# Value products in halves between key products, and the second tokens' statistics beside the keys

## The chip, the cores and the metric

The kernel runs as one program on one core of a Trainium2 chip. The metric is the device time of one execution in microseconds. Three runs of the kernel before gave a median of 2059.72 us (2059.42 to 2060.37). The core has five engines that work side by side: TensorE (PE in the rows; its weight loads are PEld), VectorE (DVE), ScalarE (ACT), GpSimd (POOL) and SyncE (SP, which here only issues DMA transfers). Each runs its own list of instructions in order and meets the others through semaphores.

## The reference

Two batches of 2048 tokens with 512 features (`x`) pass four blocks, each added to its input and each behind a layer norm. 154 context tokens per batch (`ctx_1024`) feed the two attention blocks:

```python
x = x + _L0_xattn_ref(_layernorm(x), ctx_1024, mask, wq, wk, wv, wo)        # 16 heads of 32, with a mask
x = x + _L0_ffn_ref(_layernorm(x), ...)                                     # two top-32 sparse branches around one weight
x = x + _L1_xattn_ref(_layernorm(x), ctx_1024, ctx_1024, W_Q, b_Q, ...)     # 16 heads, with biases, no mask
x = x + _L1_ffn_ref(_layernorm(x), gate_w, w_gate, w_up, w_down)            # 8 experts, each token to one of them

# an attention block
q, k, v = xn @ wq, ctx @ wk, ctx @ wv
weights = softmax(q k^T * scale + bias)
out = (weights v) @ wo
```

The change touches the two attention blocks only, in the work ahead of their loops.

## The kernel before

The 4096 tokens are cut into 8 groups of four tiles of 128 tokens (`GROUPS`, `GT`). An attention block (`layer` 0 or 1) has two parts.

**Keys and values.** `pe_kv`, `act_kv` and `dve_kv` go through eight units `u`: two batches, four quads of four heads. TensorE makes a unit's keys (line 424, eight matmul instructions in the trace) into one of two PSUM banks. ScalarE copies them out to `kf` (453) and writes their rounded high part into `kh` (457). VectorE writes the low part, `kf` minus `kh`, into `kl` (499). Two rings of two close the loop: TensorE may refill a bank once ScalarE has emptied it (`kT_free`), and ScalarE may refill `kf` once VectorE has made the low part of two units before (`k_split`). Each batch has two value products of 128 by 512: one of keys 0 to 127 behind quad 1 (line 431, `bank[4]`, taken to `va` in line 507 or 509), and one of the last 32 keys, four times over, behind quad 3 (line 437, `bank[5]`, taken to `vb` in 517 or 519). At the end VectorE zeroes the six rows of `vb` that repeat keys of `va`, in four instructions (525), and lets `vb_ready` go. Beside the keys VectorE also takes the statistics of group 0's tokens (`token_stats`, 466 and 469), GpSimd makes their scale from them (`token_scale`, 337 and 339), and VectorE normalises them (477).

**Groups.** Each engine enters once all four have passed `kv_over` (`enter_groups`); TensorE waits for `vb_ready` too. Then `ahead` prepares group 0 in each engine, and `body` runs once per group and prepares the next one between the steps of its own. In `ahead`, TensorE turns the normalised tokens (566), and for each quad makes queries (577) and products of high queries with high keys (591, 594); ScalarE takes the high queries (777), VectorE the low queries (879) and the row maxima of the products (903 and 905 with the mask in layer 0, 907 in layer 1). The maxima and the low queries set TensorE's PSUM banks free again (`qm_free`). Behind quad 0's maxima VectorE takes group 1's statistics, waits for GpSimd's scale, and normalises group 1. GpSimd in its `ahead` makes that scale (`rstd`), adds the output bias to the residual in layer 1 (`bias`, line 349), and splits the output weights `wo` into a high and a low part (372, 374).

**Transfers.** SyncE issues in program order: context, key weights, group 0's tokens, value weights, 16 small context pieces, `wq`, `wo`, eight small loads; then it waits for `kv_over`, and issues the gate weights, the masks and groups 1 and 2 of the tokens.

All buffers are placed by hand, and the order of the work is the order in which the code is written.

Of the kernel before, what the change touches and what calls it, by code (L numbers as in the profile page):

```python
# [22 lines left out]
C = D // P  # L23
# [41 lines left out]
def program(nc, x, ctxT, mask, maskT, wq0, wk0, wv0, wo0, w_ffn, b_ffn, so_cw, so_cb, so_g, so_be, so_lw, so_lb,  # L65
# [6 lines left out]
    with top:  # L72
        sems = {}

        def sem(name):
            if name not in sems:
                sems[name] = top.enter_context(nc.semaphore(name))
            return sems[name]
# [209 lines left out]
        def pool_att_setup(pool, layer):  # L288
# [29 lines left out]
            cp.then_inc(sem("selected"), 1)  # L318
            token_scale(pool, layer, 0)
            pool.sem_inc(sem("kv_over"), 1)  # L320

# [19 lines left out]
        def pool_att(pool, layer):  # L341
# [27 lines left out]
            def ahead(g, b):  # L369
                bias(g)  # L370
                rstd(g + 1)
                pool.tensor_copy(woh[:], wo[:]).then_inc(sem("wo_split"), 1)
                pool.wait_ge(sem("wo_split"), 2 * layer + 1)
                pool.tensor_tensor(wol[:], wo[:], woh[:], ALU.subtract).then_inc(sem("wo_split"), 1)
# [41 lines left out]

        def pe_kv(pe, layer):
            pe.wait_ge(sem("k_in"), (layer + 1) * 32)
            pe.wait_ge(sem("const"), 4)
            for u in range(B * QUADS):  # L420
                b, q = u // QUADS, u % QUADS
                pe.wait_ge(sem("kT_free"), layer * 8 + u + 1)
                for c in range(C):
                    mm = pe.matmul(bank[u % 2][:, 0:KEYS], wk[:, c, P * q:P * q + P], ctx_sb[:, b, c, :],
                                   start=(c == 0), stop=(c == C - 1))
                mm.then_inc(sem("kT_done"), 1)
                if q == 1:
                    pe.wait_ge(sem("wv_in"), (layer + 1) * 16)
                    pe.wait_ge(sem("v_free"), layer * 4 + 2 * b + 2)
                    for c in range(C):  # L430
                        mm = pe.matmul(bank[4][:], ctx_sb[:, b, c, 0:KA], wv[:, c, :], start=(c == 0),
                                       stop=(c == C - 1))
                    mm.then_inc(sem("v_done"), 1)
                if q == 3:
                    pe.wait_ge(sem("v_in"), (layer + 1) * 16 * 4 * C)
                    for c in range(C):
                        mm = pe.matmul(bank[5][:], ctx_b[:, b, c, :], wv[:, c, :], start=(c == 0), stop=(c == C - 1))
                    mm.then_inc(sem("v_done"), 1)
            pe.sem_inc(sem("kv_over"), 1)
# [40 lines left out]
        def dve_kv(dve, layer):  # L480
# [13 lines left out]
            for u in range(B * QUADS):  # L494
# [7 lines left out]
                if u == 0:  # L502
                    token_normalise(dve, layer, 0, False)
                if u % QUADS == 1:
                    dve.wait_ge(sem("v_done"), layer * 4 + 2 * b + 1)
                    if layer == 0:
                        dve.tensor_copy(va[:, b, :], bank[4][:]).then_inc(sem("v_free"), 1)
                    else:
                        dve.tensor_tensor(va[:, b, :], bank[4][:], bv[:], ALU.add).then_inc(sem("v_free"), 1)
                if u % QUADS == 3:  # L510
                    dve.wait_ge(sem("v_done"), layer * 4 + 2 * b + 2)
# [12 lines left out]
            for j in range(4):  # L524
                ms = dve.memset(vb[KB * j:KB * j + DUP, :, :, :], 0.0)
            ms.then_inc(sem("vb_ready"), 1)
# [341 lines left out]
        def dve_att(dve, layer):  # L868
# [56 lines left out]
            def ahead(g, b):  # L925
                for q in range(QUADS):
                    low_queries(g, q)
                    maxima(g, q)
                    if q == 0:
                        stats(g + 1)  # L930
                        normalise(g + 1)
                join_maxima(g)
# [784 lines left out]
        def _(sp):  # L1717
            def load_kv(layer):
                w = (wk0, wv0) if layer == 0 else (wk1, wv1)
                sp.dma_start(ctx_sb[:], ctxT.rearrange("b (p c) k -> p b c k", c=C)).then_inc(sem("k_in"), 16)  # L1720
                sp.dma_start(wk[:], w[0].rearrange("(p c) n -> p c n", c=C)).then_inc(sem("k_in"), 16)
                if layer == 0:
                    sp.dma_start(xr[:, 0:GT, :], x_tiles[:, 0:GT, :]).then_inc(sem("x_in"), 16)
                sp.dma_start(wv[:], w[1].rearrange("(p c) n -> p c n", c=C)).then_inc(sem("wv_in"), 16)
                for c in range(C):
# [16 lines left out]
            for n, (a, b_, g_, be_) in enumerate([(so_cw, so_cb, so_g, so_be), (si_cw, si_cb, si_g, si_be)]):  # L1742
                sp.dma_start(cw[:, n, :], a).then_inc(sem("bn_in"), 16)
                sp.dma_start(cb[:, n:n + 1], b_.rearrange("(p a) -> p a", a=1)).then_inc(sem("bn_in"), 16)
                sp.dma_start(gam[:, n:n + 1], g_.rearrange("(p a) -> p a", a=1)).then_inc(sem("bn_in"), 16)
                sp.dma_start(bet[:, n:n + 1], be_.rearrange("(p a) -> p a", a=1)).then_inc(sem("bn_in"), 16)
            sp.wait_ge(sem("kv_over"), 4)
            sp.wait_ge(sem("gate_zero"), 1)
# [18 lines left out]
            load_masks(0, 0)  # L1767
            load_x(1)
            load_x(2)
# [216 lines left out]
```

## Time and profile before

| what | value |
|---|---|
| median of three runs | 2059.72 us (2059.42 to 2060.37) |
| the profiled execution | 2059.15 us, span of its instructions 2057.4 us |
| busy in the span: PE, DVE, ACT, POOL | 87%, 61%, 40%, 35% |
| first keys and values | from the start to 42.92 us |
| first `ahead` | to about 96 us |
| second keys and values | 1118.9 to 1156.6 us |
| second `ahead` | to about 1198 us |

TensorE is the busiest engine over the whole span, but it is not so in the four stretches of the last lines: there it waits for VectorE. The share over the whole says little about these stretches. A row of the timeline gives the start of an instruction (or of several alike that follow one another, x8), its duration, the engine, the line in the kernel, what it writes and reads, and in brackets how long its engine had stood idle before it and for what.

### The profile page before, as it was taken

How to read it: one execution, taken by the hardware profiler on the slowest of the kernel's cores; microseconds unless marked ns; L12 is line 12 of the kernel's file. 1: busy time of each engine (PE TensorE's matmuls, PEld its weight loads, DVE VectorE, ACT ScalarE, POOL GpSimd, SP SyncE). 2: the span in 40 equal slices, each digit the busy share in tenths (PEclk: the TensorE clock that was granted, in tenths of full speed). 3: DMA queues.
4: the chain of work that ended last, by engine and by line, in shares of the span. 5: the costliest groups of instructions: out<-in, count | busy, mean ns of one | idle time of the engine just before them, and what ended most of it. 6: DMA issues, size and time to landing. Idle time of an engine off the chain costs nothing.

```text
span 2057.4 us, 25965 instructions
## 1 busy us (share of the span) xinstructions
PE 1799.0 (87%) x7070; PEld 941.5 (46%) x7071; DVE 1261.8 (61%) x2693; ACT 826.4 (40%) x1550; POOL 721.6 (35%) x656
## 2 busy tenths in 40 slices
PE   6599999999976589999998689999999987599997
PEld 4245544554443334444444345545555445444443
DVE  5867676767542979999987535544655334633343
ACT  3155445445543854454553233343333442211110
POOL 2155445544443036666667121211212023411111
PEclk9799999999987579999999889999999997599999
DMA  5100110000002199000001000000000007422220
GB/s 173 37 31 7 37 37 32 7 17 10 17 1 84 31 346 339 0 0 0 0 0 41 6 1 1 1 0 1 1 0 0 1 1 287 148 72 77 83 80 28
DMA packets 57215, 104.56 MB, mean 51 GB/s; under 512 B 14382, under 2 KB 18478, under 8 KB 55216
## 3 DMA queue, kind: packets, MB, share of 16 engines
q1 hardware_dynamic: 51456, 86.75, 12.5%
q0 software_dynamic: 5680, 16.85, 2.1%
q8 instruction: 38, 0.62, 0.1%
q14 instruction: 41, 0.34, 0.1%
HBM read 51.60 MB, written 53.82 MB: 51 GB/s over the span
## 4 chain that ended last, share of the span: by engine, by line
PE 64%; DVE 12%; issue 11%; POOL 6%; ACT 4%; DMA 1%; DVEq 0%; ACTq 0%; POOLq 0%; SPq 0%
PE bank L577 10%; PE bank L1590 7%; PE bank L1606 4%; DVE mtmp L903 3%; PE bank L1165 3%; PE bank L665 3%; PE bank L657 3%; PE bank L624 3%; PE bank L661 2%; PE bank L691 2%; PE bank L692 2%; PE bank L701 2%; PE bank L1149 2%; PE bank L1183 2%; PE bank L594 2%
## 5 line engine op out<-in xcount | busy, mean ns | idle before, releaser
L577 PE MATMUL bank<-xnT,wq 128*128 128x512 f32 x512 | 251.1, 625 | 4.2 <-DVE mtmp L903 1.5
L363 POOL TENSOR_TENSOR probs<-probs,mk_a 128x512 f32<-128x512 f32 x128 | 163.1, 1303 | 178.6 <-ACT probs L792 178.5
L577 PEld LDWEIGHTS bank<-xnT,wq 128*128 128x128 f32 x512 | 92.9, 195 | 124.7 <-issue 113.0
L1590 PE MATMUL bank<-w_in,mxT 128*128 x312 | 143.5, 603 | 2.1 <-DVE mxT L1656 2.1
L388 POOL TENSOR_TENSOR rcl<-rc,rch 128x256 fp32r<-128x256 f32 x32 | 23.3, 730 | 343.6 <-ACT rch L858 343.6
L657 PE MATMUL bank<-probs,va 128*32 128x512 f32 x512 | 126.9, 614 | 11.5 <-ACT probs L801 9.8
L879 DVE SCALAR_TENSOR_TENSOR ql<-bank,bq,qh 128x512 fp32r<-128x512 f32 x32 | 24.0, 751 | 180.3 <-ACT qh L777 179.3
L794 ACT ACTIVATE probs<-bank 128x512 f32<-128x512 f32 x160 | 87.8, 597 | 115.2 <-PE bank L630 87.0
L1323 DVE MATCH_REPLACE8 Wk<-m,Wk 128x512 f32<-128x512 f32 x192 | 128.3, 676 | 0.0
L792 ACT ACTIVATE probs<-bank 128x512 f32<-128x512 f32 x160 | 88.3, 596 | 92.9 <-PE bank L630 81.9
L661 PE MATMUL bank<-probs,one_a 128*32 128x512 f32 x512 | 125.2, 614 | 0.0
L1183 PE MATMUL bank<-wf,fxT 128*128 128x512 f32 x256 | 118.4, 606 | 6.2 <-ACT fxT L1228 6.2
L1314 DVE MAX8 m<-Wk 128x8 f32<-128x512 f32 x192 | 122.4, 679 | 0.3
L903 DVE TENSOR_TENSOR mtmp<-bank,mk_t 128x512 f32<-128x512 f32 x160 | 109.2, 682 | 21.0 <-PE bank L591 20.6
L1165 PE MATMUL bank<-wf,fxsT 128*128 128x512 f32 x256 | 120.8, 615 | 1.4 <-ACT fxsT L1212 1.4
L591 PE MATMUL bank<-kh,qh 128*128 128x512 f32 x256 | 82.6, 441 | 44.6 <-ACT qh L777 28.9
L1709 POOL DMA_INDIRECT out_x<-mxn,x_res x39 | 38.4, 984 | 221.4 <-DVE mxn L1670 221.4
L810 ACT ACTIVATE attnT<-bank 64x512 f32<-64x512 f32 x128 | 75.6, 590 | 84.3 <-PE bank L665 82.7
L691 PE MATMUL bank<-wo_high,attn_high 128*128 128x512 f32 x256 | 106.2, 415 | 0.1
L1636 ACT ACTIVATE sg<-bank 128x256 f32<-128x256 f32 x39 | 15.0, 385 | 221.8 <-PE bank L1590 221.8
L692 PE MATMUL bank<-wo_low,attn_high 128*128 128x512 f32 x256 | 101.7, 397 | 0.0
L392 POOL TENSOR_TENSOR attn_low<-attnT,attn_high 128x512 fp32r<-128x512 f32 x64 | 80.8, 1296 | 51.2 <-ACT attn_high L863 51.2
(253 smaller groups left out, 3935.3 us busy)
## 6 DMA issues: line engine op xcount, KB each, us to landing
sorted_tokens<-lb SPq DMA_DIRECT2D x3, 8514.0 KB, 48.5
x_res<-sorted_tokens SPq DMA_DIRECT2D x39, 258.0 KB, 2.7
sorted_tokens<-lb SPq DMA_DIRECT2D x1, 8772.0 KB, 57.7
x_res<-in_x SPq DMA_DIRECT2D x8, 1024.0 KB, 5.3
w_in<-in_w_in SPq DMA_DIRECT2D x8, 1024.0 KB, 15.0
w_down<-in_w_down SPq DMA_DIRECT2D x8, 512.0 KB, 15.5
mk_t<-in_mask SPq DMA_DIRECT2D x8, 308.0 KB, 2.9
wk<-in_wk SPq DMA_DIRECT2D x2, 1024.0 KB, 9.1
```

Of the source, the lines that this page charges most:

```text
L363: pool.tensor_tensor(pr[:, u % 10, :], pr[:, u % 10, :], (mk_a if j < 4 else mk_b)[:], ALU.add)\
L577: mm = pe.matmul(qm(u)[:], wq[:, c, P * q:P * q + P], xnT[:, c, :], start=(c == 0), stop=(c == C - 1), skip_group_check=True)
L657: pe.matmul(o[DH * j:DH * j + DH, :], va[:, b, P * q + DH * j:P * q + DH * j + DH], pr[:, slot + j, :], start=True, stop=False, skip_group ...
L661: pe.matmul(o[to:to + DH, :], one_a[:, q, :], pr[:, slot + j, :], start=(q == 0), stop=False, skip_group_check=True)
L691: pe.matmul(out_bank(t)[:], w, woh[:, q, :], start=(q == 0), stop=False, skip_group_check=True)
L692: pe.matmul(out_bank(t)[:], w, wol[:, q, :], start=False, stop=False, skip_group_check=True)
L903: dve.tensor_tensor(tmp, src, mk, ALU.add).then_inc(sem("qm_free"), 1)
L1165: mm = pe.matmul(bank[6 + t % 2][:], fxsT[:, P * c:P * c + P], wf[:, c, :], start=(c == 0), stop=(c == C - 1))
L1183: mm = pe.matmul(bank[4 + t % 2][:], fxT[:, c, P * t:P * t + P], wf[:, c, :], start=(c == 0), stop=(c == C - 1))
L1314: then(n, dve.max(m8[:, k % 2, n, :], src))
L1323: then(n, dve.match_replace(Wk[:, n, k % 2, :], m8[:, k % 2, n, :], src, GONE))
L1590: mm = pe.matmul(bank[2 + j][:], txT[:, j, P * c:P * c + P], w_in_sb[:, bass.ds(e * (C * D) + c * D, D)], start=(c == 0), stop=(c == C - 1))
```

## The change

- TensorE's four value products are cut into eight halves of two chunks each; half `k` stands behind the keys of unit `k + 1`, and the last half behind the one before it. Each product now waits for its own bank only.
- VectorE takes `va` behind units 2 and 6 (before: 1 and 5), and `vb` behind 4 and 7 (before: 3 and 7).
- The statistics of group 1 move from `ahead` to behind unit 3 of the keys; their scale moves on GpSimd to before its `kv_over`. `ahead` keeps only the normalising. On GpSimd the split of `wo` is then no longer behind that scale.
- The load of group 1's tokens moves from behind `kv_over` to behind the eight small loads; the value weights are loaded ahead of group 0's tokens in layer 0.
- Each of the four zeroing instructions covers half of the columns: those blocks of 32 that were filled.

```diff
@@ pool_att_setup
             token_scale(pool, layer, 0)
+            token_scale(pool, layer, 1)
             pool.sem_inc(sem("kv_over"), 1)
@@ pool_att: ahead
                 bias(g)
-                rstd(g + 1)
+                bias(g + 1)
                 pool.tensor_copy(woh[:], wo[:]).then_inc(sem("wo_split"), 1)
@@ pe_kv
+            def half_value(k):
+
+                v = k // 2
+                b, tail = v // 2, v % 2 == 1
+                if k % 2 == 0:
+                    pe.wait_ge(sem("v_in" if tail else "wv_in"), (layer + 1) * 16 * (4 * C if tail else 1))
+                    pe.wait_ge(sem("v_free"), layer * 4 + v + 1)
+                for c in (0, 1) if k % 2 == 0 else (2, 3):
+                    keys = ctx_b[:, b, c, :] if tail else ctx_sb[:, b, c, 0:KA]
+                    mm = pe.matmul(bank[4 + v % 2][:], keys, wv[:, c, :], start=(c == 0), stop=(c == C - 1),
+                                   skip_group_check=True)
+                if k % 2 == 1:
+                    mm.then_inc(sem("v_done"), 1)
+
@@ pe_kv, in the loop over u
                 mm.then_inc(sem("kT_done"), 1)
-                if q == 1:
-                    pe.wait_ge(sem("wv_in"), (layer + 1) * 16)
-                    pe.wait_ge(sem("v_free"), layer * 4 + 2 * b + 2)
-                    for c in range(C):
-                        mm = pe.matmul(bank[4][:], ctx_sb[:, b, c, 0:KA], wv[:, c, :], start=(c == 0),
-                                       stop=(c == C - 1))
-                    mm.then_inc(sem("v_done"), 1)
-                if q == 3:
-                    pe.wait_ge(sem("v_in"), (layer + 1) * 16 * 4 * C)
-                    for c in range(C):
-                        mm = pe.matmul(bank[5][:], ctx_b[:, b, c, :], wv[:, c, :], start=(c == 0), stop=(c == C - 1))
-                    mm.then_inc(sem("v_done"), 1)
+                if u >= 1:
+                    half_value(u - 1)
+            half_value(2 * QUADS - 1)
             pe.sem_inc(sem("kv_over"), 1)
@@ dve_kv
                 if u == 0:
                     token_normalise(dve, layer, 0, False)
-                if u % QUADS == 1:
+                if u == 3:
+                    token_stats(dve, layer, 1)
+                if u in (2, 6):
                     dve.wait_ge(sem("v_done"), layer * 4 + 2 * b + 1)
...
-                if u % QUADS == 3:
+                if u in (4, 7):
+                    b = u // 7
                     dve.wait_ge(sem("v_done"), layer * 4 + 2 * b + 2)
...
             for j in range(4):
-                ms = dve.memset(vb[KB * j:KB * j + DUP, :, :, :], 0.0)
+                halves = vb[KB * j:KB * j + DUP, :, :, :].rearrange("p b q (h r n) -> p (b q) h r n", h=2, r=2)
+                ms = dve.memset(halves[:, :, :, j % 2, :], 0.0)
             ms.then_inc(sem("vb_ready"), 1)
@@ dve_att: ahead
                     if q == 0:
-                        stats(g + 1)
                         normalise(g + 1)
@@ block.sync: load_kv
                 sp.dma_start(wk[:], w[0].rearrange("(p c) n -> p c n", c=C)).then_inc(sem("k_in"), 16)
+                sp.dma_start(wv[:], w[1].rearrange("(p c) n -> p c n", c=C)).then_inc(sem("wv_in"), 16)
                 if layer == 0:
                     sp.dma_start(xr[:, 0:GT, :], x_tiles[:, 0:GT, :]).then_inc(sem("x_in"), 16)
-                sp.dma_start(wv[:], w[1].rearrange("(p c) n -> p c n", c=C)).then_inc(sem("wv_in"), 16)
@@ block.sync, behind the small loads
+            sp.wait_ge(sem("x_in"), 16)
+            sp.dma_start(xr[:, GT:2 * GT, :], x_tiles[:, GT:2 * GT, :]).then_inc(sem("x_in"), 16)
             sp.wait_ge(sem("kv_over"), 4)
...
             load_masks(0, 0)
-            load_x(1)
             load_x(2)
```

On TensorE, in the keys and values, as the program lists the instructions (`bank<-ctxT,wk` are keys, `bank<-wv,...` values; x4 is one unit of keys or one whole value product). Before:

```order
L424 MATMUL bank<-ctxT,wk 128x154 x8
L431 MATMUL bank<-wv,ctxT 128x512 x4
L424 MATMUL bank<-ctxT,wk 128x154 x8
L437 MATMUL bank<-wv,ctx_b 128x512 x4
L424 MATMUL bank<-ctxT,wk 128x154 x8
```

And now:

```order
L439 MATMUL bank<-ctxT,wk 128x154 x8
L428 MATMUL bank<-wv,ctxT 128x512 x2
L439 MATMUL bank<-ctxT,wk 128x154 x4
L428 MATMUL bank<-wv,ctxT 128x512 x2
L439 MATMUL bank<-ctxT,wk 128x154 x4
L428 MATMUL bank<-wv,ctx_b 128x512 x2
L439 MATMUL bank<-ctxT,wk 128x154 x4
```

Whole value products behind two units of keys have become halves (x2) behind one unit each, and the product of `ctx_b` starts two units sooner.

On VectorE, in the first `ahead`, from the last maximum of quad 0 (`mxb`) to quad 1's low queries (`ql`). Before:

```order
L905 TENSOR_REDUCE mxb<-mtmp 128x4x4
L466 BN_STATS bn<-x_res 128x6 x4
L469 BN_AGGR mv<-bn 128x2 x4
L477 TENSOR_SCALAR xn<-x_res,mv,rs 128x512 x4
L879 SCALAR_TENSOR_TENSOR ql<-bank,zero,qh 128x512
```

And now:

```order
L915 TENSOR_REDUCE mxb<-mtmp 128x4x4
L483 TENSOR_SCALAR xn<-x_res,mv,rs 128x512 x4
L889 SCALAR_TENSOR_TENSOR ql<-bank,zero,qh 128x512
L913 TENSOR_TENSOR mtmp<-bank,mk_t 128x512
```

The statistics have gone from between the maxima and the normalising.

On SyncE, from the last of the small loads to the tokens (`x_res`). Before:

```order
L1746 DMA bet<-in_si_be 128x1
L1749 DMA gate_w<-in_gate_w 128x4x8
L1759 DMA mk_t<-in_mask 128x4x154
L1762 DMA mk_a<-in_maskT 128x512
L1764 DMA mk_b<-in_maskT 32x512 x4
L1753 DMA x_res<-in_x 128x4x512 x2
```

And now:

```order
L1755 DMA bet<-in_si_be 128x1
L1757 DMA x_res<-in_x 128x4x512
L1760 DMA gate_w<-in_gate_w 128x4x8
L1770 DMA mk_t<-in_mask 128x4x154
L1773 DMA mk_a<-in_maskT 128x512
L1775 DMA mk_b<-in_maskT 32x512 x4
L1764 DMA x_res<-in_x 128x4x512
```

One of the two token loads has moved ahead of the gate weights, whose issue waits for `kv_over`.

## Rows read from the trace of the kernel before

**Rows 1.** Waits, 0 to 80 us: engine line <- releaser: us, times, longest.
```profile
PE bank L591 <- DVE ql L879: 11.8, 1, 11.8
...
PE bank L566 <- DVE vb L525: 7.7, 1, 7.7
```

**Rows 2.** Timeline, first attention, start of groups: start us, us, instruction [idle before].
```profile
58.97 0.69 ACT L777 ACTIVATE qh<-bank,zero 128x512 fp32r<-128x512 f32 x1 [6.61 <-PE bank L577]
...
59.77 2.46 DVE L466 BATCH_NORM_STATS2 bn<-x_res 128x6 f32<-128x512 f32 x4
...
64.00 1.89 POOL L372 CAST wo_high<-wo 128x2048 fp32r<-128x2048 f32 x1
64.30 7.41 DVE L477 TENSOR_SCALAR xn<-x_res,mv,rs 128x512 f32<-128x512 f32 x4 [1.75 <-POOL rs L339]
65.97 4.55 POOL L374 TENSOR_TENSOR wo_low<-wo,wo_high 128x2048 fp32r<-128x2048 f32 x1
71.64 0.74 DVE L879 SCALAR_TENSOR_TENSOR ql<-bank,zero,qh 128x512 fp32r<-128x512 f32 x1
```

**Rows 3.** Timeline, same stage, quad 2's low queries.
```profile
80.48 0.75 DVE L879 SCALAR_TENSOR_TENSOR ql<-bank,zero,qh 128x512 fp32r<-128x512 f32 x1 [1.51 <-ACT qh L777]
```

**Rows 4.** Timeline, second attention, start of groups.
```profile
1170.63 3.70 PE L577 MATMUL bank<-xnT,wq 128*128 128x512 f32 x8
...
1176.72 1.92 DVE L477 TENSOR_SCALAR xn<-x_res,mv,rs 128x512 f32<-128x512 f32 x4 [1.64 <-POOL rs L339]
1178.55 0.75 DVE L879 SCALAR_TENSOR_TENSOR ql<-bank,bq,qh 128x512 fp32r<-128x512 f32 x1
...
1180.61 5.17 PE L577 MATMUL bank<-xnT,wq 128*128 128x512 f32 x8
...
1186.54 0.75 DVE L879 SCALAR_TENSOR_TENSOR ql<-bank,bq,qh 128x512 fp32r<-128x512 f32 x1 [4.26 <-ACT qh L777]
```

**Rows 5.** Groups of instructions, VectorE, 0 to 43.3 us: busy, mean ns, idle before.
```profile
L499 DVE TENSOR_TENSOR kl<-kf,kh 32x128 fp32r<-32x128 f32 x64 | 12.3, 229 | 7.1 <-ACT kh L457 6.7
L525 DVE MEMSET vb<- 6x1024 f32 x4 | 3.6, 912 | 1.0 <-issue 0.7 <-DVE vb L517 0.3
...
L517 DVE COPY vb<-bank 32x128 f32<-32x128 f32 x8 | 2.3, 287 | 0.1
```

**Rows 6.** Groups of instructions, VectorE, 1119 to 1157 us.
```profile
L499 DVE TENSOR_TENSOR kl<-kf,kh 32x128 fp32r<-32x128 f32 x64 | 12.3, 228 | 3.6 <-ACT kh L457 3.1
...
L509 DVE TENSOR_TENSOR va<-bank,bv 128x512 f32<-128x512 f32 x2 | 1.4, 692 | 2.4 <-PE bank L431 2.3
```

**Rows 7.** Timeline, first attention, keys and values.
```profile
10.17 2.47 DVE L466 BATCH_NORM_STATS2 bn<-x_res 128x6 f32<-128x512 f32 x4 [2.37 <-DMA x_res<-in_x]
...
12.89 5.38 PE L431 MATMUL bank<-wv,ctxT 128*128 128x512 f32 x8 [1.18 <-DMA wv<-in_wv]
...
13.13 1.58 DVE L499 TENSOR_TENSOR kl<-kf,kh 32x128 fp32r<-32x128 f32 x8 [0.16 <-ACT kh L457]
13.34 1.09 POOL L339 TENSOR_TENSOR rs<-ve,expo 128x4 f32<-128x4 f32 x1
...
21.14 0.63 SPq L1746 DMA_DIRECT2D bet<-in_si_be  x1
...
42.00 0.91 DVE L525 MEMSET vb<- 6x1024 f32 x1 [0.25 <-issue]
```

**Rows 8.** DMA issues, 0 to 80 us: KB each, median us to landing.
```profile
x_res<-in_x SPq DMA_DIRECT2D x4, 1024.0 KB, 5.7
...
bet<-in_si_be SPq DMA_DIRECT2D x1, 0.5 KB, 5.0
```

**Rows 9.** Timeline, second attention, last zeroing.
```profile
1155.27 4.53 POOL L349 TENSOR_TENSOR x_res<-x_res,mk_a 128x2048 f32<-128x2048 f32 x1 [25.80 <-DMA mk_a<-in_bo]
1155.64 0.91 DVE L525 MEMSET vb<- 6x1024 f32 x1 [0.25 <-issue]
```

**Rows 10.** Busy time by engine, granted clock, first keys and values.
```profile
0.00:43.40 43.40, 26.69 (x96) 17.09 (x98) 27.73 (x108) 17.29 (x73) 11.41 (x32) 0.96 0.56 167
```

## The prediction

> **What bounds the kernel now.** I read the list of waits first, then the timeline of the stretches it points to, and the groups of instructions for sums. In the first attention TensorE has two long waits for VectorE: 11.8 us for one low-query instruction, and 7.7 us for the last zeroing of `vb` [rows 1]. The first lies in `ahead`. The reader is to see in [rows 2] that quad 1's high queries are there at 58.97 + 0.69 = 59.66 us, and that VectorE takes them only at 71.64. In between it makes group 1's statistics from 59.77, waits 1.75 for GpSimd's scale, and normalises from 64.30 for 7.41. That last step takes 1.92 in the second attention [rows 4]; here it runs beside GpSimd's two splits of `wo`, from 64.00 to 70.52 [rows 2]. So VectorE ends last here, and TensorE stands behind it. The keys and values end with VectorE too, at 42.00 + 0.91 = 42.92 [rows 7]; it idled in them, mostly for ScalarE's high parts, which were late because TensorE was in a whole value product [rows 5, 6]. A microsecond taken from VectorE in these two stretches is one off the end; elsewhere in the span it is not, and the change leaves the loops alone.
>
> **Part 1: `ahead`, first attention.** Removed behind quad 0's maxima: the statistics and the wait, 64.30 − 59.77 = 4.5 us. The splits of `wo` start at `kv_over`, near 40 us, instead of 64.00; they last 6.5 us and are done before 50, so normalising costs 1.9, not 7.4. It then ends at 59.77 + 1.9 = 61.7, quad 1's queries have long been ready, and `ql` starts at 61.7 instead of 71.64: −9.9. Quad 2's low queries waited another 1.51 for ScalarE [rows 3], because the query product before it ran at a lower clock behind the long wait, as its sister in the second attention did (5.17 us for what took 3.70 ten microseconds sooner [rows 4]). With no wait to cool it that goes as well: −1.5. Together −11.4; it is −9.9 if the clock falls all the same, and −6 if the splits still ran beside the normalising.
>
> **Part 2: `ahead`, second attention.** Statistics and wait go again, but quad 1's queries are late next: their product ends at 1170.63 + 3.70 = 1174.33, and ScalarE needs some 0.75 more, so `ql` starts at 1175.1, not 1178.55: −3.45 [rows 4]. Quad 2's `ql` waited 4.26 for a product of 5.17; at 3.70 it gains 1.5 more: −4.9. Between −3.4 and −6.3 (the whole stretch of 1178.55 − 1172.3).
>
> **Part 3: keys and values, second attention.** VectorE stood idle 3.6 us before `kl` and 2.4 before `va` [rows 6]. With halves, TensorE puts at most half a product between two units of keys, and ScalarE stays ahead of VectorE; I let 5.4 of these 6.0 go. Added: the statistics, 64.30 − 1.75 − 59.77 = 2.8 [rows 2]. Each zeroing covers half the columns: with time in step, 0.46 for 0.912 [rows 5], four times, −1.8; at worst none. Sum −5.4 + 2.8 − 1.8 = −4.4; bounds −1 (half of the idle stays, full zeroing for two of four) and −5.
>
> **Part 4: keys and values, first attention.** The swap of the two loads lets group 0's tokens land where the value weights did, 12.9 instead of 10.2 [rows 7]. From there VectorE has the statistics (2.8), four units of `kl` at 12.3 / 8 = 1.54, normalising (1.9) and one `va` (0.7) [rows 4 to 6]: it reaches group 1's statistics at 24.5. SyncE issues that load at 21.14 + 0.63 = 21.8 [rows 7]; a load of this size lands 5.7 later [rows 8], at 27.5. So the added wait is 3.0 us. Queued behind it on VectorE are units 4 to 7 of `kl`; ScalarE stops two units later for them, and TensorE's third and fourth value products wait for `vb`. Behind the wait come 2.8 + 4 × 1.54 + 2.3 + 0.7 + 4 × 0.46 + 1.0 for issue = 14.8, which ends at 42.3 instead of 42.92: −0.6. Bounds of the load: 24.5 or sooner (no wait, −3.6), and 21.14 + 5.0 + 5.7 = 31.8, if its data start only when the last small load has landed [rows 8] (+3.7). I take 27.5, since most of these small loads are 0.5 KB.
>
> The splits of `wo` now fall beside the zeroing. One zeroing in the second attention ran beside GpSimd's bias addition at its usual 0.91 [rows 9], so I take nothing; were it held to the splits' end, near 46.5, it would cost 4.
>
> The Trainium skill's page "SBUF — State Buffer", section "Who interferes with whom", speaks against the new places on GpSimd: a VectorE instruction with two SBUF inputs, as `kl` is, contends with a GpSimd instruction that reads SBUF, and the second to start fully blocks. Group 1's scale, 1.09 us in [rows 7], now stands beside `kl`, so by the rule each attention pays up to 1.1 and the sum would be 2.2 smaller. In [rows 7] group 0's scale already lies on a unit of `kl`, which took 1.58 against a mean of 1.54, so by the row it costs nothing that shows, and the trace decides.
>
> **Sum.** −11.4 − 4.9 − 4.4 − 0.6 = −21.3 on the profiled execution's 2059.15, that is 2037.9; that execution lies 0.57 below the median of the runs, so I forecast 2038.4 us.
>
> **Rivals.**
> - *Half the gain.* The second tokens land at 31.8 (+4.3 on Part 4), both query products stay at the lower clock (+3.0), zeroing costs what it did (+1.8 in each attention): −21.3 + 10.9 = −10.4, 2049. For it: TensorE still idles from its last value product to the first turn, and the level after such a wait is not steady. Against: three mishaps of separate causes.
> - *More than forecast.* The tokens land before VectorE asks (−3.0), and two or three further products of the stretches behind run at the full clock (1.5 each): about −28, 2031.
> - *No change.* The load does not in fact come sooner. VectorE then stands at unit 3 until it lands; 21 us later than 27.5, near 49, all is given back: 2059. Against: nothing that the engines hold is in its way, only loads that had landed by 26.1.
> - *Slower.* Eight halves between keys leave short waits on TensorE where there was one stretch, and the clock stays at 1.2 GHz in both key stages. TensorE was busy 26.7 of 43.4 us at a mean granted clock of 0.96 [rows 10]. Its work at half speed would be 26.7 us longer; of that the idle time of 16.7 less the 7.7 at the end [rows 1] could take up 9.0. That is +17.7 a stage, +35 in both, against −21: 2073. It decides the sign once about three quarters of these matmuls run at the lower level. Against: this very stage had waits before, and held 0.96.
>
> **How the numbers follow.** Forecast 0.60 (2033 to 2044), half the gain 0.18, more 0.13, no change 0.04, slower 0.05. The first three are all faster by over 0.2% (4 us, about what a measurement of this kernel tells from no change): 0.91, with 0.04 for the same and 0.05 slower. The range of 2031 to 2047 holds the forecast and its bounds, and leaves out the ends of the second case and the last two.
>
> **What would show it.** Right: between quad 0's last maximum and quad 1's `ql` in the first `ahead` stands one normalising of 1.9 us; TensorE's wait of 11.8 is gone; the splits of `wo` lie near 40 to 47; in the second attention `vb` is zeroed near 33 us behind the first keys, and `kl` waits under a microsecond in all; a zeroing takes about 0.46; VectorE waits some 3 us for tokens behind unit 3. Wrong: a wait for the tokens over 7 us, a granted clock near 0.5 in the key stages, or a new wait of TensorE at quad 1 or 2 that takes up what the old one gave.

## The result and the profile after

The changed kernel takes 2036.08 us (median of four runs, 2034.13 to 2036.59), the kernel before 2059.57 (2055.39 to 2060.37): a ratio of 0.9888 with an interval of 0.9871 to 0.9905, or −23.5 us for a forecast of −21.3. In a later comparison the ratio was 0.9906 (0.9890 to 0.9923), −18.6 us, because the kernel before then had a median of 2054.72; the changed kernel stayed at 2036.09. Both differences lie round the forecast. What moves the kernel before by 5 us from one comparison to the next is a part of the story below.

The profiled execution took 2034.13 us, its instructions 2032.3. Cut at instructions that both kernels have, in us:

| stage | before | after | difference | forecast |
|---|---|---|---|---|
| start to first turn of tokens (PE L566, now L576) | 43.42 | 44.79 | +1.37 | −0.6 |
| first turn to the product on the joined maxima, first attention | 52.88 | 42.71 | −10.17 | −11.4 |
| first key to turn, second attention | 38.12 | 33.21 | −4.91 | −4.4 |
| turn to that product, second attention | 40.82 | 33.36 | −7.46 | −4.9 |
| from there to the end | 859.57 | 855.70 | −3.87 | 0 |

(The first four add up to −21.2. What lies between the two attentions differs by less than 0.1.)

Read first what TensorE and VectorE wait for in the waits from 0 to 80 us of the changed kernel (engine, line, releaser: us in all, times, longest):

```profile
DVE bn L472 <- DMA x_res<-in_x: 9.9, 2, 5.2
...
PE bank L576 <- DVE vb L535: 4.5, 1, 4.5
PE bank L428 <- DVE vb L526: 4.4, 1, 4.4
...
PE bank L601 <- DVE ql L889: 1.7, 1, 1.7
```

The 11.8 us of [rows 1] have become 1.7. The wait ahead of the first turn is 4.5 for 7.7. Of these 3.2, the shorter zeroing makes 2.1, as with all columns zeroed the wait is 6.57 (below). Another wait of 4.4, ahead of TensorE's last value product, is new. On top is what VectorE waits for tokens, twice.

The timeline of the changed kernel where the 11.8 us were (start, duration, engine, line; in brackets the idle time before) answers [rows 2, 3]:

```profile
60.30 0.69 ACT L787 ACTIVATE qh<-bank,zero 128x512 fp32r<-128x512 f32 x1 [6.61 <-PE bank L587]
60.50 0.69 DVE L915 TENSOR_REDUCE mxb<-mtmp 128x16 f32<-128x512 f32 x1
...
61.10 1.90 DVE L483 TENSOR_SCALAR xn<-x_res,mv,rs 128x512 f32<-128x512 f32 x4
62.92 0.74 DVE L889 SCALAR_TENSOR_TENSOR ql<-bank,zero,qh 128x512 fp32r<-128x512 f32 x1
...
63.72 0.50 PE L601 MATMUL bank<-kh,qh 128*128 128x512 f32 x1 [1.71 <-DVE ql L889]
...
65.64 5.30 PE L587 MATMUL bank<-xnT,wq 128*128 128x512 f32 x8 [0.66 <-DVE mtmp L913]
...
71.69 0.75 DVE L889 SCALAR_TENSOR_TENSOR ql<-bank,zero,qh 128x512 fp32r<-128x512 f32 x1 [1.43 <-ACT qh L787]
```

From the last maximum of quad 0 to quad 1's low queries it is now 62.92 − 60.50 = 2.4 us, and the normalising between them takes 1.90, not 7.41. But quad 2's query product still takes 5.30 us, and its low queries still wait 1.43, as they did before (1.51). That product's granted clock, from the windows of the two query products around the wait (start:end, length, then busy time and instructions of PE, PEld, DVE, ACT and POOL, granted clock, DMA share, GB/s):

```profile
56.57:60.27 3.70, 3.70 (x8) 1.43 (x8) 3.63 (x6) 0.00 (x0) 0.00 (x0) 1.00 0.00 0
65.64:70.94 5.30, 5.29 (x8) 2.07 (x8) 4.51 (x7) 0.00 (x0) 0.00 (x0) 0.69 0.00 0
```

Eight instructions each time: the first eight ran at 2.4 GHz throughout, the second at a mean of 0.69 of it, so for most of the time at the level of 1.2.

The second attention, timeline of the changed kernel, answers [rows 4]:

```profile
1147.84 3.70 PE L587 MATMUL bank<-xnT,wq 128*128 128x512 f32 x8 [0.69 <-ACT xnT L780]
...
1156.06 1.91 DVE L483 TENSOR_SCALAR xn<-x_res,mv,rs 128x512 f32<-128x512 f32 x4
...
1158.86 0.75 DVE L889 SCALAR_TENSOR_TENSOR ql<-bank,bq,qh 128x512 fp32r<-128x512 f32 x1 [0.89 <-ACT qh L787]
...
1160.86 3.70 PE L587 MATMUL bank<-xnT,wq 128*128 128x512 f32 x8
```

Quad 1's low queries wait 0.89 for ScalarE, and the product behind them holds 3.70.

Keys and values of the second attention, groups of VectorE's instructions from 1110 to 1143.2 us (busy us, mean ns | idle before), answer [rows 6]:

```profile
L505 DVE TENSOR_TENSOR kl<-kf,kh 32x128 fp32r<-32x128 f32 x64 | 12.3, 228 | 0.4
...
L535 DVE MEMSET vb<- 6x512 f32 x4 | 1.9, 485 | 0.6 <-DVE vb L528 0.2
...
L517 DVE TENSOR_TENSOR va<-bank,bv 128x512 f32<-128x512 f32 x2 | 1.4, 692 | 0.1
```

The idle time is gone, 3.6 to 0.4 before `kl` and 2.4 to 0.1 before `va`; a zeroing takes 485 ns for 912.

Keys and values of the first attention, timeline of the changed kernel, answer [rows 7, 8]:

```profile
12.96 2.47 DVE L472 BATCH_NORM_STATS2 bn<-x_res 128x6 f32<-128x512 f32 x4 [5.16 <-DMA x_res<-in_x]
...
22.24 0.43 SPq L1757 DMA_DIRECT2D x_res<-in_x  x1
...
29.48 2.47 DVE L472 BATCH_NORM_STATS2 bn<-x_res 128x6 f32<-128x512 f32 x4 [4.73 <-DMA x_res<-in_x]
...
32.20 1.55 DVE L505 TENSOR_TENSOR kl<-kf,kh 32x128 fp32r<-32x128 f32 x8
...
32.70 1.02 POOL L340 TENSOR_TENSOR rs<-ve,expo 128x4 f32<-128x4 f32 x1
...
41.89 1.89 POOL L373 CAST wo_high<-wo 128x2048 fp32r<-128x2048 f32 x1 [6.55 <-DVEq L537]
41.92 2.37 DVE L535 MEMSET vb<- 6x512 f32 x4 [0.16 <-DVE vb L526]
...
44.79 3.79 PE L576 MATMUL bank<-ident,xn 128*128 128x128 f32 x16 [4.49 <-DVE vb L535]
```

Issued at 22.24, the second tokens are there at 29.48, 7.2 us later; VectorE waits 4.73 for them, and the zeroing ends at 44.29 instead of 42.92.

### The profile page after: what moved, and what is told of

It is laid out like the page before. It is cut to its first block, busy times and chain, and to the rows that moved or that the text cites. A ratio compares the mean times of both kernels' runs of the same rounds, so it can differ in the third digit from the quotient of the medians.

```text
span 2032.3 us, 25969 instructions
## 1 busy us (share of the span) xinstructions
PE 1787.5 (88%) x7070; PEld 935.0 (46%) x7071; DVE 1252.4 (62%) x2693; ACT 826.2 (41%) x1550; POOL 721.4 (35%) x656
## 4 chain that ended last, share of the span: by engine, by line
PE 63%; DVE 13%; issue 12%; POOL 6%; ACT 4%; SPq 1%; DMA 1%; DVEq 0%; ACTq 0%; POOLq 0%
PE bank L587 10%; PE bank L1599 7%; PE bank L1615 4%; DVE mtmp L913 3%; PE bank L1174 3%; PE bank L675 3%; PE bank L667 3%; PE bank L634 3%; PE bank L671 2%; PE bank L701 2%; PE bank L702 2%; PE bank L711 2%; PE bank L1158 2%; PE bank L1192 2%; PE bank L604 2%
## 5 line engine op out<-in xcount | busy, mean ns | idle before, releaser
L587 PE MATMUL bank<-xnT,wq 128*128 128x512 f32 x512 | 246.4, 615 | 4.7 <-DVE mtmp L913 2.0
## 6 DMA issues: line engine op xcount, KB each, us to landing
w_in<-in_w_in SPq DMA_DIRECT2D x8, 1024.0 KB, 14.9
```

Source lines behind the costliest of these rows:

```text
L587: mm = pe.matmul(qm(u)[:], wq[:, c, P * q:P * q + P], xnT[:, c, :], start=(c == 0), stop=(c == C - 1), skip_group_check=True)
```

## The experiments

The theory is the prediction's: the gain comes from VectorE's work taken out of `ahead` and put into idle time that the halves open beside the keys, with the splits moved away from the normalising. The rivals are that one part alone makes it, that the splits' place did not matter, and that what is left over is the clock.

**One part alone, in both directions.** The statistics alone, on the kernel before:

```diff
             token_scale(pool, layer, 0)
+            token_scale(pool, layer, 1)
...
-                rstd(g + 1)
+                bias(g + 1)
...
+                if u == 3:
+                    token_stats(dve, layer, 1)
...
-                        stats(g + 1)
                         normalise(g + 1)
...
+            sp.wait_ge(sem("x_in"), 16)
+            sp.dma_start(xr[:, GT:2 * GT, :], x_tiles[:, GT:2 * GT, :]).then_inc(sem("x_in"), 16)
             sp.wait_ge(sem("kv_over"), 4)
...
-            load_x(1)
```

> The kernel before with one part of the change: group 1's statistics behind unit 3 of the keys, their scale on GpSimd before kv_over, its tokens loaded behind the small loads. Value products whole, zeroing whole, loads of group 0 as before. Theory (the statistics give the gain of the two starts of groups, and the halves are what hides their cost in the keys): the starts of groups take about 10 us and 5 us less, as in the changed kernel, but the keys and values grow, in the first attention by the wait for the tokens plus 2.8 us (about +7, since vb and the next value product stand behind them), in the second by +2.8. Sum about -5, 2054 us. Rival (the halves are not needed to hide the statistics): keys and values grow by at most 1 to 2 us, sum -13 or more, 2046 or below.

And the rest without them, the same lines undone on the changed kernel (group 1's tokens loaded where they were before, too):

> The changed kernel without its move of the statistics: they stand in the starts of groups as before, the load of group 1's tokens behind kv_over, the splits of wo behind group 1's scale. Halves, zeroing of half the columns and the swap of the two loads stay. Theory: the starts of groups take what they took before (wait of TensorE near 11.8 us in the first attention, normalising 7.4 us beside the splits); keys and values end sooner: in the first attention near 37 us (-6), in the second near -7.5 us against the kernel before. Sum about -13, 2046 us. Rival (the gain in the keys comes from the shorter zeroing alone): -2 us an attention, sum -4, 2056 us.

The statistics alone took 2053.79 us (2049.07 to 2055.76) beside 2053.71 for the kernel before: 0.9993 (0.9983 to 1.0003), no change. By stages both keys and values became longer, +8.60 and +3.73, and both `ahead` shorter, −7.83 and −5.15: −0.65 in all. The timeline of VectorE, and that of TensorE, show where the keys lost it:

```profile
28.84 2.47 DVE L467 BATCH_NORM_STATS2 bn<-x_res 128x6 f32<-128x512 f32 x4 [3.76 <-DMA x_res<-in_x]
```

```profile
32.86 5.91 PE L432 MATMUL bank<-wv,ctxT 128*128 128x512 f32 x8 [7.00 <-DVE vb L520]
...
52.02 3.92 PE L569 MATMUL bank<-ident,xn 128*128 128x128 f32 x16 [7.72 <-DVE vb L528]
```

With whole products, the third one waits for `vb`, which stands on VectorE behind the tokens and the statistics: TensorE stops for 7.00 us, then runs the product at a lower clock (5.91 us; the same product took 3.67 in the kernel before, and its sister at 40.71 takes 3.60). The turn starts at 52.02. Of the −5 expected nothing came: the keys cost 1.6 and 0.9 more than forecast, and the first `ahead` gave 7.8 for 10, as its first query product ran for 5.99 us instead of 3.70.

The rest without the statistics took 2041.32 (2040.41 to 2046.14), 0.9946 (0.9930 to 0.9963) of the kernel before in the same comparison. Its stages give −13.65, of which −5.43 and −7.03 lie in the keys and values: without the statistics the turn starts at 37.99. In `ahead` nothing is won, as its timeline from 30 to 70 us shows:

```profile
58.52 1.89 POOL L372 CAST wo_high<-wo 128x2048 fp32r<-128x2048 f32 x1
...
58.83 7.41 DVE L482 TENSOR_SCALAR xn<-x_res,mv,rs 128x512 f32<-128x512 f32 x4 [1.74 <-POOL rs L339]
...
66.95 0.79 PE L598 MATMUL bank<-kh,qh 128*128 128x512 f32 x1 [11.76 <-DVE ql L886]
```

So by stages the parts are worth 0.65 and 13.65, and 21.2 together. Of the 6.9 between, 3.4 lie in the keys: the statistics cost 8.60 and 3.73 there beside whole products, 6.80 and 2.12 beside halves. The other 3.5 lie in the starts of the groups and are the clock's: the two first query products took 5.99 and 6.02 in the run with the statistics alone, and 3.70 both times in the changed kernel. A second profile of the changed kernel has them at 5.74 and 5.93, and gives −14.9 for the same four stages. So some 3 us can be put down to the halves making room, not 7. In time each part also falls short of the whole, 2053.79 and 2041.32 against 2036.08, which was timed in another comparison. The first rival is out in both forms.

**The splits of `wo` beside the normalising again,** by holding GpSimd until quad 1's high queries:

```diff
                 bias(g + 1)
+                pool.wait_ge(sem("a_qh"), at(ATT, "a_qh", layer * GROUPS, 2))
                 pool.tensor_copy(woh[:], wo[:]).then_inc(sem("wo_split"), 1)
```

> The changed kernel, but GpSimd waits in the first attention for ScalarE's high queries of quad 1 before it splits wo, so that the splits fall on the normalising of group 1 again. In the second attention the bias addition already comes later than that, so nothing moves there. Theory (the normalising took 7.4 us because of the splits): it starts at about 61.1 us, as in the changed kernel, and takes 6.5 to 7.5 us instead of 1.9; TensorE's wait at quad 1 grows from 1.7 to about 7; 5 us slower than the changed kernel. Rival (it was slow for another cause, for instance the token loads in flight at that time): 1.9 to 2.5 us, no change.

2040.7 us, and the first attention's `ahead` 6.4 longer than the changed kernel's (49.11 for 42.71). Its timeline from 59 to 80 us:

```profile
60.52 7.77 DVE L484 TENSOR_SCALAR xn<-x_res,mv,rs 128x512 f32<-128x512 f32 x4
60.57 1.89 POOL L374 CAST wo_high<-wo 128x2048 fp32r<-128x2048 f32 x1 [25.74 <-ACT qh L788]
62.55 4.54 POOL L376 TENSOR_TENSOR wo_low<-wo,wo_high 128x2048 fp32r<-128x2048 f32 x1
...
69.00 0.79 PE L602 MATMUL bank<-kh,qh 128*128 128x512 f32 x1 [7.57 <-DVE ql L890]
```

Normalising takes 7.77 us once the splits run beside it, with statistics long done. The splits' place is worth 5.9 us of VectorE, and TensorE pays it. Beside the zeroing they cost nothing: in the changed kernel the four zeroings take 2.37 us with the splits beside them at 41.89, and 2.37 in the second attention without any.

**All columns zeroed,** as before:

```diff
-                halves = vb[KB * j:KB * j + DUP, :, :, :].rearrange("p b q (h r n) -> p (b q) h r n", h=2, r=2)
-                ms = dve.memset(halves[:, :, :, j % 2, :], 0.0)
+                ms = dve.memset(vb[KB * j:KB * j + DUP, :, :, :], 0.0)
```

> The changed kernel with the zeroing over all columns again. Theory (a zeroing's time goes with its columns, and it stands alone on the path to vb_ready): each takes 0.91 us instead of about 0.41, the first turn of TensorE comes 2.0 us later in both attentions, 4 us in all. Rival (something else, such as the last low parts or the entry of the engines, sets the turn): under 1 us later.

2042.27 us. The turns come 2.38 and 2.11 later, where the zeroing itself is four times 0.43 plus three gaps of 0.25 instead of 0.14, 2.0 in all. From its timeline, the last zeroing and the turn:

```profile
45.57 0.91 DVE L534 MEMSET vb<- 6x1024 f32 x1 [0.25 <-issue]
...
47.17 3.06 PE L575 MATMUL bank<-ident,xn 128*128 128x128 f32 x12 [6.57 <-DVE vb L534]
```

The time is in step with the columns, and lies whole on the path. That the run is 6.2 us longer than the changed kernel, not 4.5, goes with its two first query products, 6.03 and 5.87 us for 3.70.

**The tokens' wait.** First, group 1's tokens ahead of `wq` and `wo`:

```diff
             load_kv(0)
+            sp.wait_ge(sem("x_in"), 16)
+            sp.dma_start(xr[:, GT:2 * GT, :], x_tiles[:, GT:2 * GT, :]).then_inc(sem("x_in"), 16)
             load_qo(0)
...
-            sp.wait_ge(sem("x_in"), 16)
-            sp.dma_start(xr[:, GT:2 * GT, :], x_tiles[:, GT:2 * GT, :]).then_inc(sem("x_in"), 16)
```

> The changed kernel with the load of group 1's tokens issued ahead of the query and output weights (wq, wo) instead of behind the small loads, so at about 16.5 us instead of 22.2. Theory (VectorE's 4.7 us wait for these tokens behind unit 3 is wholly on the path to the first turn): they land near 22 to 23 us, the wait is gone, the first turn of TensorE comes at about 40 us instead of 44.8, 4.7 us gained. Rival (behind that wait VectorE would have waited for ScalarE or TensorE anyway): under 2 us gained.

2031.44 us, with the turn at 39.74 instead of 44.79. Timeline:

```profile
16.19 0.47 SPq L1751 DMA_DIRECT2D x_res<-in_x  x1
...
24.43 2.47 DVE L472 BATCH_NORM_STATS2 bn<-x_res 128x6 f32<-128x512 f32 x4
...
39.74 3.91 PE L576 MATMUL bank<-ident,xn 128*128 128x128 f32 x16 [6.00 <-DVE vb L535]
```

The second statistics start without a wait, and the 4.73 us come back as 5.05 at the turn: the wait was on the path in full.

Then also group 0's tokens ahead of the value weights again, which undoes the swap:

> As the run before this one, and group 0's tokens loaded ahead of the value weights again, as the kernel before had it. Theory (VectorE alone bounds the first keys, from the landing of group 0's tokens on): it starts at 10.2 instead of 12.9 us and the first turn comes 2 to 2.7 us sooner again, near 37.5 us. Rival (TensorE's halves then wait for the value weights, and pass it on): no gain over the run before this one, near 40 us.

2030.03 us; the turn at 39.37, only 0.37 sooner, though group 0's statistics start at 10.07 instead of 12.96. Now the value weights are late. From its timeline, TensorE's first half:

```profile
12.82 3.04 PE L428 MATMUL bank<-wv,ctxT 128*128 128x512 f32 x4 [1.85 <-DMA wv<-in_wv]
```

In this run the order of the two loads made next to no difference, as one of the engines waits either way: the expected 2 to 2.7 us missed, and the rival came. That first half ran at a granted clock of 0.63. The run with all three edits, further down, has these same loads.

**The wait at quad 1.** The normalising moved behind all maxima:

```diff
-                    if q == 0:
-                        normalise(g + 1)
                 join_maxima(g)
+                normalise(g + 1)
```

> The changed kernel with group 1's normalising moved from behind quad 0's maxima to behind the last maxima and their joining, where TensorE turns the maxima and scores before it needs these tokens. From the first turn to the turn of the maxima the changed kernel took 42.7 us in the first attention and 33.4 in the second. Theory (VectorE is the bound of the first of these stretches, and the clock fell there because of TensorE's 1.7 us wait at quad 1): 1.9 us less, and the query product of quad 2 at 3.7 instead of 5.3 us, 1.4 more: 39.4 us. Rival on the clock (it falls without that wait too): 1.9 us less only, or less than that. In the second attention 0 to 0.9 us less, where quad 1 does not wait for VectorE's normalising.

2030.57 us. In the first attention, first `ql` to the joined maxima takes 30.32 for 33.66. The timeline of TensorE shows quads 2 and 3:

```profile
63.01 3.70 PE L587 MATMUL bank<-xnT,wq 128*128 128x512 f32 x8 [0.66 <-DVE mtmp L913]
...
70.27 3.70 PE L587 MATMUL bank<-xnT,wq 128*128 128x512 f32 x8 [0.66 <-DVE mtmp L913]
```

With no normalising between quads 0 and 1, the wait of 1.71 is gone, and quad 2's product runs at 3.70: 1.9 of normalising and the 1.4 that quad 2's low queries waited for the slower product, 3.3. Normalising at 83.31, behind the maxima, holds up nothing: TensorE's turn of group 1 follows at 87.22 without a wait. In the second attention, where quad 1's queries were late anyway, nothing changed (24.22 for 24.20).

**All three together,** the two loads and the late normalising, beside the changed kernel in the same comparison:

> The changed kernel with the three edits together: group 1's tokens loaded ahead of the query and output weights, group 0's tokens ahead of the value weights, group 1's normalising behind the last maxima. By the stages of the runs that had them one by one: first turn near 39.4 us (-5.4), starts of groups 39.1 us in the first attention (-3.6), 33 to 36 in the second (the first query product runs at either clock level, 2.4 us apart). Theory: the gains add, about -9 us against the changed kernel of the same call, with 2.4 us more or less from the clock. Rival: with the tokens early the first turn meets the lower clock level, as in both runs with early tokens (11.0 and 11.5 us from the first turn to the first low queries, against 9.1), and the sum is -6 to -7.

> The changed kernel, word for word, timed against the kernel before in five rounds and profiled once more. Theory: the ratio of 0.9888 stands, 0.987 to 0.991; the last part (from the second attention's turn of the maxima to the end) takes 855 to 857 us in its profile again. Rival (part of the gain was the chance of those executions): 0.991 to 0.994 or the last part near 860.

2024.21 us (2023.4 to 2025.99), a ratio of 0.9853 (0.9836 to 0.9869) to the kernel before, and 11.9 less than the changed kernel's 2036.09 (2034.51 to 2036.83), where 9 were expected. Against the first profile of the changed kernel the gain is again in the first attention: −7.02 at the turn, −3.40 behind it. From its timeline, the first half and the turn:

```profile
12.90 1.98 PE L428 MATMUL bank<-wv,ctxT 128*128 128x512 f32 x4 [1.81 <-DMA wv<-in_wv]
...
37.77 3.73 PE L576 MATMUL bank<-ident,xn 128*128 128x128 f32 x16 [4.56 <-DVE vb L535]
```

The same instructions with the same loads started their first half 0.08 later than in the run with both loads and ended it 0.98 sooner (14.88 for 15.86): it ran at a granted clock of 1.00 for 0.63, and the turn came at 37.77, not 39.37. So undoing the swap of the two loads is worth 0.37 us with the first half at the lower clock, and 2.0 (39.74 to 37.77) with it at the full one.

**The clock by itself.** Three runs asked how much of such differences belongs to the change at all: the kernel before unchanged once more, and the kernel before with one or two added memsets of VectorE ahead of the first zeroing, which shift all that follows and change nothing else:

```diff
+            if layer == 0:
+                for n in range(1):     # 2 in the other
+                    dve.memset(ql[:].bitcast(F32), 0.0).then_inc(sem("shifted"), 1)
+                    dve.wait_ge(sem("shifted"), n + 1)
             for j in range(4):
```

> The kernel before, word for word, profiled once more. In its first profile the time from the second attention's turn of the maxima to the end was 859.6 us, in the changed kernel 855.7, and in the four variants 855.0 to 856.5, though no code differs there. Theory (that execution of the kernel before happened to be slow there): 855 to 857 us, and a span of 2052 to 2054. Rival (the code before it does change that part): 859 to 860 again, span near 2057.

> The kernel before with two extra zeroings of ql, a buffer not yet in use, ahead of the zeroing of vb in the first attention only: everything behind comes 3.7 to 4 us later, no other work changes. In both profiles of the kernel before, the gate stage, from its first turn to its last count, took 65.9 us, and in the eight profiles of changed kernels 63.4 to 63.9, with no code differing there; the granted clock in its second 8 us was 0.79 in the former, 1.00 in the latter. Theory (the level of the clock there depends on when the stage is reached): with the shift the gate stage takes 63 to 64 us, or at any rate not 65.9. Rival (it hangs on something that the changes have in common): 65.9 us again.

> As the shifted kernel before, with one extra zeroing of ql instead of two, so everything behind comes about 1.9 us later. Theory (the gate stage's clock level hangs on the moment at which it is reached, and the larger shift happened to meet the same level): 63 to 64 us from the first gate turn to the last count in at least this one. Rival (it does not hang on the moment): 65.9 us again.

Unchanged: 2058.9 us, each stage within 0.4 of the first profile of the kernel before, 859.8 in the last part again: the expectation that this part had been slow by the chance of one execution failed. Two memsets: 2063.4 us, the turn 4.5 later than in the first profile and the rest as before. One memset: the turn 1.9 later, but 2056.06 us, 2.8 less than unchanged, though it has more to do. The kernel before, beside them, took 2057.69, 2054.72 (median of seven, 2051.83 to 2057.57) and 2055.01: it falls on either side by itself, and next to the 2055.01 of its own comparison the memset gained nothing. From the timelines of TensorE, second attention, first the kernel before once more, then with one memset:

```profile
1161.07 6.18 PE L577 MATMUL bank<-xnT,wq 128*128 128x512 f32 x8 [0.69 <-ACT xnT L770]
```

```profile
1163.85 3.70 PE L581 MATMUL bank<-xnT,wq 128*128 128x512 f32 x8 [0.69 <-ACT xnT L774]
```

And from the windows of some 47 matmuls in the gates of the experts, in the same two kernels:

```profile
1723.40:1731.40 8.00, 7.03 (x47) 5.39 (x47) 4.79 (x21) 3.28 (x7) 0.00 (x0) 0.79 1.02 420
```

```profile
1723.70:1731.70 8.00, 5.65 (x47) 3.79 (x46) 6.16 (x29) 3.65 (x9) 0.00 (x0) 1.00 1.02 417
```

The first query product takes 6.18 or 3.70 with the same instructions and the same wait of 0.69 before it, and the gates are at 0.79 or 1.00 in these 8 us (that stage takes 65.9 us in both profiles of the kernel before, 66.0 with two memsets and 63.8 with one; 63.3 to 63.9 in all ten profiles of changed kernels). With a shift of 1.9 us at the start both places look as in the changed kernel, and with one of 4.5 us neither. The shift did not only help: in the first attention the first query product took 5.36 for 3.70. Whether the shift or the chance of that one execution did this is not shown, as two profiles of the changed kernel differ in the same way, and which moment decides the level was not found.

## Why the prediction came out as it did

**Part 1, the first `ahead`: −10.17 for −11.4.** The mechanism stands: statistics and GpSimd's wait are gone from there, normalising is down to 1.90, and the splits did it, as their return showed (7.77). The failed step is "with no wait to cool it that goes as well: −1.5". There is a wait of 1.71 at quad 1, because normalising still stands ahead of `ql`, and the product behind it ran at 5.30. Without the wait it ran at 3.70, shown by the late normalising. The bound of −9.9 given for this case was met within 0.3. Its size also is not steady: in the second profile of the changed kernel this stage took 46.35 us, since its first query product took 5.74 instead of 3.70 and quad 2's 6.77 instead of 5.30.

**Part 2, the second `ahead`: −7.46 for −4.9.** The new wait for late queries came as worked out, 0.89, and quad 2's product took 3.70. From the first `ql` on the stage lost 5.00, the forecast's size. The other 2.46 is the first query product at 3.70 instead of 6.16 (11.62 to 9.16 us from turn to `ql`); the kernel before shows the same with one memset, and the second profile of the changed kernel shows it undone (11.39). It takes this part past the forecast's bound of −6.3; the forecast put nothing on that product, and no run ties its level to the change.

**Part 3, keys and values, second attention: −4.91 for −4.4.** Of the idle time 5.5 went where the forecast let 5.4 go; the zeroing gave 2.0 for 1.8, with the gaps.

**Part 4, keys and values, first attention: +1.37 for −0.6.** One term was off. VectorE reached the statistics at 23.18 + 1.58 = 24.76 (24.5 forecast), and behind the wait came 44.29 − 29.48 = 14.8 us (14.8 forecast). The load is the miss: it landed 7.2 us after issue, not 5.7, and was issued 0.4 later. The 5.7 of [rows 8] is the median of four loads that differ: one took 8.3 behind the context and the key weights, the three from 42 us on took 6.2, 5.1 and 5.1. Here `wq`, `wo` and eight small loads stood ahead; issued ahead of all these, at 16.19, the same load took 5.6. Which of them made it later was not tried apart. The bound of 31.8 held it.

**The splits beside the zeroing** cost nothing, as taken. The Trainium skill's page "SBUF — State Buffer", section "Who interferes with whom", would have had group 1's scale on GpSimd and a unit of `kl` exclude each other; the trace does not agree: 1.55 us for `kl` at 32.20 beside the scale at 32.70, against a mean of 1.54, and the scale took 1.02, no longer than elsewhere.

**The rest.** Behind the second attention 3.87 us went in code that the change does not touch, 2.2 of it in the gates' clock; the forecast had nothing there. Each of the ten profiles of changed kernels has 3.1 to 4.6 of it, but one memset in the kernel before gives 2.83 as well. So the sum was met by a miss of 3.2 us in Parts 1 and 4 and a gain of some 6 (2.46 and 3.87) that no step of the prediction accounts for: that the total came so near is in part luck. The comparison that gave −18.6 would fit a kernel before that had part of this gain by itself; no profile of it shows that. Of the rivals, "more than forecast" came in half: a further query product ran at the full clock and so did one stretch of the gates, while its other half, tokens that land before VectorE asks, did not. The slower one did not come: the key stages kept their clock, 0.91 in the second (0.86 before) and 0.96 in the first as in [rows 10], from the windows of the changed kernel:

```profile
0.00:44.70 44.70, 26.11 (x96) 16.81 (x97) 28.60 (x116) 17.29 (x73) 15.21 (x36) 0.96 0.55 170
```

## What to carry to other kernels

Work moved off a waiting stage pays only if the stage that takes it has idle time where it lands: the statistics alone gained nothing (2053.79 for 2053.71), and beside finer pieces on TensorE the same move gained some 5 us (2041.32 to 2036.08, part of it the clock's). Look at what an instruction runs beside before shortening it (a normalising of 1.9 us cost 7.8 beside two splits), and issue the load that an engine will wait for ahead of those that nobody waits for yet. Before a few microseconds are put down to an edit, profile both kernels more than once, shift the old one by an instruction, and see what the unchanged stages do.

## What the runs showed of the hardware

- Behind a wait of 1.71 us at quad 1, TensorE's next query product fell to a mean granted clock of 0.69 and took 5.30 us for 3.70. In all six profiles with this wait (1.71 to 1.73) the product took 5.20 to 6.77; in the two without it 3.70, at 1.00.
- The level at which a stage starts differed between two profiles of one kernel, and between the kernel before and the same kernel shifted by 1.9 us: the first query product took 3.70 or between 5.35 and 6.18 us, the gates 63.3 to 63.9 or 65.9 to 66.0. The Trainium skill's page "TensorE: Matmul & The Clock Gate", section "Part 1: The HAM clock gate", says that one kernel shows different numbers of slow matmuls from run to run; the profiles here agree.
- VectorE's normalising (four instructions of 128 by 512) takes up to 7.77 us for 1.9 beside GpSimd's splits of `wo`; GpSimd's two took 1.89 and 4.54 there, as they did beside the zeroing (1.89 and 4.53). VectorE alone paid.
